# A 192-channel gating stage: z and output projection as 128 + 64 channels in array halves, with a second copy of the image

## The diff under test

z's contraction over 192 channels was two matmuls of 96 rows for each of three output groups. It becomes one matmul of 128 rows for each group, and then one of 64 rows: groups 0 and 1 take their 64 rows in the two row halves of the array, group 2 alone. For this the image is loaded a second time as 128 + 64 partitions, the 64 in both halves (`PIECES`), normed in place with a rearranged copy of the statistics; `wz` is loaded in the same layout. The output's 192 channels were two blocks of 96 columns of the array; they become one of 128 columns, and one of 64 columns in which each half of the array takes 256 of the 512 positions (`HALVES`). VectorE gathers the results back into blocks of 96 with four adds instead of two.

```diff
 SIDE = C - 128
+HALVES = ((0, slice(0, T // 2)), (SIDE, slice(T // 2, T)))
 PIECES = ((0, P, 0, 0, 0), (SIDE, P, 1, 0, P), (0, SIDE, 1, 1, 0), (0, SIDE, 1, 1, SIDE))
...
         elif step == "xn":
-            dve.wait_ge(at[X_IN[i]], 16)
-            if i >= 2:
-                dve.wait_ge(at["z_mm"], N2 * (i - 1))
+            dve.wait_ge(at[XN_IN[i]], 16 * len(PIECES))
...
+            blk = tokens(xn, i)
             for t in range(NH):
-                nc.vector.tensor_scalar(xn[i % 2][:, t, :], tokens(x, i)[:, t, :], m.gn_mean[:, t:t + 1],
-                                        m.gn_rstd[:, t:t + 1], ALU.subtract, ALU.mult).then_inc(at["xn_done"], 1)
+                nc.vector.tensor_scalar(blk[:, t, :], blk[:, t, :], stats[:, 0, t:t + 1], stats[:, 1, t:t + 1],
+                                        ALU.subtract, ALU.mult).then_inc(at["xn_done"], 1)
...
             pe.wait_ge(at["xn_done"], NH * (i + 1))
             if n >= 2:
                 pe.wait_ge(at["z_out"], n - 1)
-            for t in range(NH):
-                ins = nc.tensor.matmul(m.ps[:, Z + n % 2, :], wz[:, t, o * 128:(o + 1) * 128], xn[i % 2][:, t, :],
-                                       start=(t == 0), stop=(t == NH - 1))
-            ins.then_inc(at["z_mm"], 1)
+            blk = tokens(xn, i)
+            nc.tensor.matmul(m.ps[:, Z + n % 2, :], wz[:, 0, o * 128:(o + 1) * 128], blk[:, 0, :], start=True, stop=False)
+            sides = {0: (), 1: ((0, slice(0, SIDE)), (1, slice(SIDE, 128))), 2: ((2, slice(0, SIDE)),)}[o]
+            for v, rows in sides:
+                nc.tensor.matmul(m.ps[:, Z + (N2 * i + v) % 2, :], wz[rows, 1, v * 128:(v + 1) * 128], blk[rows, 1, :],
+                                 start=False, stop=True, tile_position=(rows.start, 0)).then_inc(at["z_mm"], 1)
         elif step == "out":
...
             for t in range(N2):
                 pe.wait_ge(at["gated"], N2 * i + t + 1)
-                ins = nc.tensor.matmul(m.ps[0:P, OUT + o, :], wo[:, t, o * P:(o + 1) * P], h[i % 2][:, t, :],
-                                       start=(t == 0), stop=(t == N2 - 1))
-            ins.then_inc(at["out_mm"], 1)
+                if o == 0:
+                    ins = nc.tensor.matmul(m.ps[:, OUT, :], wo[:, t, 0:128], h[i % 2][:, t, :], start=(t == 0), stop=(t == N2 - 1))
...
+                for side, half in HALVES:
+                    ins = nc.tensor.matmul(m.ps[side:side + SIDE, OUT + 1, half], wo[:, t, 128:128 + SIDE], h[i % 2][:, t, half],
+                                           start=(t == 0), stop=(t == N2 - 1), tile_position=(0, side))
...
     def out_vector(dve, at, i, step, c):
-        blk = tokens(x, i)[:, c, :]
-        nc.vector.tensor_tensor(blk, blk, m.ps[0:P, OUT + c, :], ALU.add).then_inc(at["summed"], 1)
-        dve.wait_ge(at["summed"], n + 1)
-        block_stats(m, blk, c, i)
+        blk = tokens(x, i)
+        if c == 0:
...
+            nc.vector.tensor_tensor(blk[:, 0, :], blk[:, 0, :], m.ps[0:P, OUT, :], ALU.add).then_inc(at["summed"], 1)
+            nc.vector.tensor_tensor(blk[SIDE:P, 1, :], m.ps[P:128, OUT, :], blk[SIDE:P, 1, :], ALU.add).then_inc(at["summed"], 1)
+            dve.wait_ge(at["summed"], 4 * i + 1)
+        else:
+            dve.wait_ge(at["out_mm"], 3 * (i + 1))
+            for side, half in HALVES:
+                nc.vector.tensor_tensor(blk[0:SIDE, 1, half], m.ps[side:side + SIDE, OUT + 1, half], blk[0:SIDE, 1, half],
+                                        ALU.add).then_inc(at["summed"], 1)
+            dve.wait_ge(at["summed"], 4 * (i + 1))
+        block_stats(m, blk[:, c, :], c, i)
...
+                for p0, p1, t, half, q0 in PIECES:
+                    sp.dma_start(tokens(xn, 0)[q0:q0 + p1 - p0, half, :], tokens(x1, 0)[p0:p1, t, :]).then_inc(at[XN_IN[0]], 16)
+                for p0, p1, t, half, q0 in PIECES:
+                    sp.dma_start(wz[q0:q0 + p1 - p0, half, :], a["in_proj_w"][t * P + p0:t * P + p1, D2:]).then_inc(at["wz_in"], 16)
                 sp.dma_start(tokens(x, 0), tokens(x1, 0)).then_inc(at[X_IN[0]], 16)
-                sp.dma_start(wz, a["in_proj_w"].rearrange("(t p) o -> p t o", p=P)[:, :, D2:]).then_inc(at["wz_in"], 16)
...
                 for i in range(1, NT):
+                    for p0, p1, t, half, q0 in PIECES:
+                        sp.dma_start(tokens(xn, i)[q0:q0 + p1 - p0, half, :], tokens(x1, i)[p0:p1, t, :]).then_inc(at[XN_IN[i]], 16)
                     sp.dma_start(tokens(x, i), tokens(x1, i)).then_inc(at[X_IN[i]], 16)
```

More of the change, by code:

```diff
@@ L2218, in finish_scan @@
     m.start(2)
-    wz = m.take(NH, D2, parts=P)
+    wz = m.take(NH, D2)
     wo = m.take(N2, C)
@@ L2222, in finish_scan @@
     ln = LayerNorm(m, N2, 128, cols[:, 0, :], cols[:, 1, :])
-    xn = [m.take(NH, T, parts=P) for _ in range(2)]
+    stats = m.take(2, NH)
+    xn = m.take(NH, L)
     assert m.top <= 6 * SLOT
@@ L2228, in finish_scan @@
     X_IN = [f"x_in_{i}" for i in range(NT)]
-    names = ["filled", *X_IN, "wz_in", "wo_in", "cols_in", "xn_done", "z_mm", "z_out", "gated", "out_mm", "summed"] + ln.names
+    XN_IN = [f"xn_in_{i}" for i in range(NT)]
+    names = ["filled", "stats_kept", *X_IN, *XN_IN, "wz_in", "wo_in", "cols_in", "xn_done", "z_mm", "z_out", "gated", "out_mm", "summed"] + ln.names
     MEAN, VAR, Z, OUT = (0, 2), (1, 3), 4, 6
@@ L2245, in norm_scalar @@
             if i >= 2:
-                act.wait_ge(at["out_mm"], NH * (i - 1))
+                act.wait_ge(at["out_mm"], 3 * (i - 1))
             ln.act_out(act, at, h[i % 2], i)
@@ L2268, in norm_vector @@
         elif step == "xn":
-            dve.wait_ge(at[X_IN[i]], 16)
-            if i >= 2:
-                dve.wait_ge(at["z_mm"], N2 * (i - 1))
+            dve.wait_ge(at[XN_IN[i]], 16 * len(PIECES))
+            if i == 0:
+                dve.wait_ge(at["stats_kept"], 2 * len(PIECES))
+            blk = tokens(xn, i)
             for t in range(NH):
-                nc.vector.tensor_scalar(xn[i % 2][:, t, :], tokens(x, i)[:, t, :], m.gn_mean[:, t:t + 1],
-                                        m.gn_rstd[:, t:t + 1], ALU.subtract, ALU.mult).then_inc(at["xn_done"], 1)
+                nc.vector.tensor_scalar(blk[:, t, :], blk[:, t, :], stats[:, 0, t:t + 1], stats[:, 1, t:t + 1],
+                                        ALU.subtract, ALU.mult).then_inc(at["xn_done"], 1)
     def norm_gpsimd(pool, at, i, step):
@@ L2285, in out_tensor @@
             if n == 0:
-                pe.wait_ge(at["wz_in"], 16)
+                pe.wait_ge(at["wz_in"], 16 * len(PIECES))
             pe.wait_ge(at["xn_done"], NH * (i + 1))
@@ L2289, in out_tensor @@
                 pe.wait_ge(at["z_out"], n - 1)
-            for t in range(NH):
-                ins = nc.tensor.matmul(m.ps[:, Z + n % 2, :], wz[:, t, o * 128:(o + 1) * 128], xn[i % 2][:, t, :],
-                                       start=(t == 0), stop=(t == NH - 1))
-            ins.then_inc(at["z_mm"], 1)
+            blk = tokens(xn, i)
[4 more added lines that the diff above has]
+                                 start=False, stop=True, tile_position=(rows.start, 0)).then_inc(at["z_mm"], 1)
         elif step == "out":
             if i == 0:
-                pe.wait_ge(at["wo_in"], 16)
+                pe.wait_ge(at["wo_in"], 48)
             else:
-                pe.wait_ge(at["summed"], NH * (i - 1) + o + 1)
+                pe.wait_ge(at["summed"], 4 * (i - 1) + 2 * (o + 1))
             for t in range(N2):
                 pe.wait_ge(at["gated"], N2 * i + t + 1)
-                ins = nc.tensor.matmul(m.ps[0:P, OUT + o, :], wo[:, t, o * P:(o + 1) * P], h[i % 2][:, t, :],
-                                       start=(t == 0), stop=(t == N2 - 1))
-            ins.then_inc(at["out_mm"], 1)
+                if o == 0:
+                    ins = nc.tensor.matmul(m.ps[:, OUT, :], wo[:, t, 0:128], h[i % 2][:, t, :], start=(t == 0), stop=(t == N2 - 1))
+                    if t == N2 - 1:
+                        ins.then_inc(at["out_mm"], 1)
+                    continue
+                for side, half in HALVES:
+                    ins = nc.tensor.matmul(m.ps[side:side + SIDE, OUT + 1, half], wo[:, t, 128:128 + SIDE], h[i % 2][:, t, half],
+                                           start=(t == 0), stop=(t == N2 - 1), tile_position=(0, side))
+                    if t == N2 - 1:
+                        ins.then_inc(at["out_mm"], 1)
     def out_scalar(act, at, i, step, o):
@@ L2317, in out_vector @@
     def out_vector(dve, at, i, step, c):
-        n = i * NH + c
-        dve.wait_ge(at["out_mm"], n + 1)
-        blk = tokens(x, i)[:, c, :]
-        nc.vector.tensor_tensor(blk, blk, m.ps[0:P, OUT + c, :], ALU.add).then_inc(at["summed"], 1)
-        dve.wait_ge(at["summed"], n + 1)
-        block_stats(m, blk, c, i)
+        blk = tokens(x, i)
+        if c == 0:
+            dve.wait_ge(at[X_IN[i]], 16)
+            dve.wait_ge(at["out_mm"], 3 * i + 1)
```

(15 more changed lines are left out.)

## What the kernel has to compute

```python
xz = einsum('bhwc,oc->bhwo', xn, in_proj_w)
xa, z = split(xz, 2, axis=-1)                  # z: 384 channels
...                                            # convolution and four scans of xa give y
y = layernorm(y) * out_norm_w + out_norm_b     # over the 384 channels
y = y * silu(z)
x = x + einsum('bhwd,cd->bhwc', y, out_proj_w) # back to 192 channels
```

## Where the time went without the edit

| | |
|---|---|
| median of 3 runs | 26121.35 us (26116.81 to 26125.41) |
| profiled execution | 26128.78 us, its span 26127.0 us |
| TensorE busy | 24017.7 us (92%) |
| VectorE busy | 22517.5 us (86%) |
| ScalarE busy | 21233.2 us (81%) |
| GpSimd busy | 20376.0 us (78%) |
| DMA moved | 988.41 MB, mean 38 GB/s |

### Its profile

How to read it: one execution, slowest core, us unless ns; L and a number is a source line. 1 busy time by engine, 2 the same in 40 slices (tenths; PEclk the granted TensorE clock), 3 DMA queues, 4 the chain that set the end, 5 groups by cost and what they waited for, 6 DMA issues and landing times. The chain is left out here.

```text
span 26127.0 us, 441298 instructions
## 1 busy us (share of the span) xinstructions
PE 24017.7 (92%) x150944; PEld 17761.7 (68%) x150944; DVE 22517.5 (86%) x22512; ACT 21233.2 (81%) x42120; POOL 20376.0 (78%) x13385
## 2 busy tenths in 40 slices
PE   8999989998899998999989998899988999889998
PEld 4688646886468864688646886468864688646886
DVE  6799867998679986799867998679986799867998
ACT  5799757997579975799757997589975899758997
POOL 3699846998369984699846998479983799837998
PEclk9999999999899999999999999999999999999999
DMA  0111101111011110111101111011110111101111
GB/s 9 36 51 51 43 7 36 51 51 44 6 36 51 51 44 7 36 51 51 44 6 37 51 51 44 6 37 51 51 44 6 37 51 51 44 5 38 51 51 44
DMA packets 663606, 988.41 MB, mean 38 GB/s; under 512 B 223520, under 2 KB 234656, under 8 KB 658080
## 3 DMA queue, kind: packets, MB, share of 16 engines
q1 hardware_dynamic: 661344, 959.54, 12.6%
HBM read 892.17 MB, written 67.11 MB: 37 GB/s over the span
## 5 line engine op out<-in xcount | busy, mean ns | idle before, releaser
L1475 DVE TENSOR_TENSOR_SCAN arena<-arena,ps 128x512 f32<-128x512 f32 x12288 | 14604.7, 1258 | 165.0 <-PE ps L1638 123.8
L1875 ACT ACTIVATE arena<-arena 128x512 f32<-128x512 f32 x12288 | 8415.5, 720 | 81.2 <-PE ps L1677 81.2
L2092 POOL TENSOR_TENSOR arena<-arena 128x1536 f32<-128x1536 f32 x2304 | 7982.1, 3477 | 9.0 <-ACT arena L1907 8.7
L1677 PE MATMUL ps<-ident,arena 128*128 128x128 f32 x49152 | 6598.3, 274 | 23.6 <-POOL arena L2092 10.2
L1677 PEld LDWEIGHTS ps<-ident,arena 128*128 128x128 f32 x49152 | 5589.3, 141 | 556.0 <-issue 435.5
L1630 PE MATMUL ps<-arena 128*128 128x128 f32 x24576 | 3191.6, 279 | 361.5 <-DVE arena L1475 361.0
L1630 PEld LDWEIGHTS ps<-arena 128*128 128x128 f32 x24576 | 2928.6, 192 | 669.8 <-DVE arena L1475 470.9
L1638 PE MATMUL ps<-ident,arena 128*128 128x128 f32 x18432 | 2657.9, 275 | 161.5 <-DVE arena L1475 156.1
L1638 PE MATMUL ps<-ident,scaled 128*128 128x128 f32 x18432 | 2620.4, 274 | 79.0 <-DVE arena L1475 77.7
L2092 POOL TENSOR_TENSOR arena<-arena,spare 128x1536 f32<-128x1536 f32 x768 | 2665.1, 3470 | 30.2 <-ACT arena L1907 15.8
L1638 PEld LDWEIGHTS ps<-ident,arena 128*128 128x128 f32 x18432 | 2093.6, 141 | 595.0 <-DVE arena L1475 406.0
(11 more groups left out here) (211 smaller groups left out, 37157.9 us busy)
## 6 DMA issues: line engine op xcount, KB each, us to landing
arena<-rows SPq DMA_DIRECT2D x2304, 256.0 KB, 3.1
spare<-rows SPq DMA_DIRECT2D x768, 256.0 KB, 3.1
arena<-x SPq DMA_DIRECT2D x18, 1536.0 KB, 12.5
x<-arena SPq DMA_DIRECT2D x16, 1536.0 KB, 10.7
arena<-x SPq DMA_DIRECT2D x64, 384.0 KB, 9.0
out<-arena SPq DMA_DIRECT2D x64, 384.0 KB, 3.0
rows<-xd SPq DMA_DIRECT2D x256, 64.0 KB, 1.6
arena<-L_conv_in_proj_w SPq DMA_DIRECT2D x24, 288.0 KB, 3.1
```

What stands on the lines that cost most here:

```text
L1475: nc.vector.tensor_tensor_scan(flip(states(b, n, t)), flip(states(b, n, t)), flip(bank(b, n, t)), carry[:, k, N2 * n + t:N2 * n + t + 1], ...
L1677: ins = nc.tensor.matmul(m.ps[:, t, j * 128:(j + 1) * 128], states(b, n, t)[:, j * 128:(j + 1) * 128], m.ident[:, :], start=(n == SUMS[t][ ...
L1875: nc.scalar.activation(states(b, n, t), delta[:, b % 2, t, :], ACT.Exp, scale=aneg[:, b // NT, t, n:n + 1]).then_inc(at["da_ready"], 1)
L2092: nc.gpsimd.tensor_tensor(out, out, each, ALU.mult).then_inc(at["hp_ready"], 1)
```

## Forecast, written ahead of the run

It took the loop GpSimd closes as the bound: idle time before the gate plus its own work, 13.26 us a tile. Later gates 24 us, head 10 us, tail some 3 us back: 31 us more, 26150 us (26105 to 26195).

## Measured

Run time stayed within half a per cent, up by 0.15%.

The changed kernel takes 26166.38 us (median of 20 runs, 26154.65 to 26176.71) against 26125.79 us (median of 20 runs) before: 40.6 us more, a ratio of 1.0015 with a 95% interval of 1.0009 to 1.002. The profiled execution's span is 26167.8 us, 40.8 us above the span before.

What follows compares the result with a forecast made beforehand.

Steps and rivals of the forecast that it cites:

- within 0.2%: Whole kernel: time within 0.2% of the kernel before, chance 0.61, against 0.11 faster and 0.28 slower.
- The sum of 31 us: Whole kernel, eight images: 24 us from later gates plus 10 us at the head, less some 3 us at the tail.
- the late first z group: Steady tile: first z group needs six passes, not four, moving silu and gate by 0.43 us a tile, 24 us.
- VectorE's extra add fits beside that later silu: Steady tile, VectorE: an extra add of about 0.67 us fits beside the delayed silu, so adds nothing to the sum.
- its strongest way to a slower kernel: Steady tile: extra adds push centring behind the later silu by another 0.6 us, 34 us more, near 26185 us.
- The earlier variance: Steady tile, TensorE: variance starts when its sum is ready, about 0.6 us sooner, but is not worth anything.
- silu waits for z: Steady tile: z ready at about 3065.05 us instead of 3064.2, past the table load's end at 3064.61 us.
- Head and tail: Stage's ends: four loads instead of one cost about 1.2 us more, 10 us in eight images; tail returns some 3.

## Looking back

### Why the prediction came out as it did

The prediction gave 26150 us (26105 to 26195) and called "within 0.2%" likeliest; measured were 26166.38 us, 0.15% more than before. The sum of 31 us was close to the 32.4 us that the stage lost over eight images, but not for the reasons given: its terms were off, and their errors cancelled by luck.

**Main cause.** A tile of the gating stage went from 13.25 to 14.14 us because the output's rearrangement gives VectorE one more add, of 32 partitions and 0.70 us, between its scaling and its centring of the next tile. VectorE has no gap there, and that stretch (2.15 us before, 3.10 after) lies in a loop with GpSimd: squares, gates and sum, then scaling, adds, statistics, norm, centring, ScalarE's squares, and GpSimd's squares again. Of the 0.95 us that the stretch grew by, the add itself is 0.73, from its start to the next instruction's; the rest was not followed up. With the first z group early and the add in place the tile stayed at 14.14 us; with the add moved into idle time as well it was 13.28 us and the kernel 26119.45 us, a ratio to before of 1.0 (0.999 to 1.0009). Moving the add alone gave 13.88 us, because the late first z group was the next limit.

**The step that failed: "VectorE's extra add fits beside that later silu".** It was weighed against the silu alone: silu 0.43 us later, so VectorE has that long. But the add is 0.70 us, and centring had no slack before (its first block ended at 3065.19 us, the silu that comes ahead of ScalarE's squares at 3065.23 us). The prediction named this as its strongest way to a slower kernel, but left it out of its sum. The rows of one tile before show how tight the stretch was: VectorE has no idle time in it from scaling to centring.

**The late first z group: right mechanism, wrong size and hidden.** Forecast was 0.43 us a tile, for two passes more. With the add out of the way it was worth 0.63 us (13.88 against 13.25). With z's 64-row parts run over all 128 rows, which counts those channels twice, the tile was 13.69 us (one run): 0.44 us for the passes, about 0.2 us for the step from 128 to 64 rows, which the sum had left out. In the changed kernel none of it showed by itself, as taking it away alone changed nothing.

The page "TensorEngine Tiling (Array Packing)" of the Trainium skill says under Key Properties that changing the tiling mode drains TensorE. The trace shows a pause there, as a drain would make: the first 64-row weight load starts 0.95 us after the one before it, where neighbours in the same shape are 0.43 us apart; about 0.2 us reached the tile.

**The earlier variance: it came, and was worth nothing, but not because silu waits for z.** In the kernel with the early first z group and the late add TensorE had less to do, the scaling started sooner (6.62 us after the gate for 7.11), silu waited for z no longer, and the tile was still 13.28 us. The scaling's end hangs on GpSimd's sum of the next tile: 1.14 us after it before, 1.15 us after it in the changed kernel and in the one with both edits. And the gate hangs on the scaling: ScalarE finishes the scaled tile, loads its table and runs the silu one straight after the other, before the change (to 3063.32, 3064.61 and 3065.23 us) as in the kernel with both edits. With the scaling's factor read from PSUM instead of SBUF the three multiplies took 1.88 us for 3.66, GpSimd's second sum 1.09 us for 1.42, and the tile fell from 14.14 to 13.55 us with every add in place; with the early z group and the late add besides it fell to 12.70 us and the kernel to 26100.53 us, a ratio of 0.9987 (0.9977 to 0.9996).

The page "SBUF — State Buffer" of the Trainium skill, under Who interferes with whom, says that a VectorE instruction with two SBUF inputs contends with a GpSimd instruction that reads SBUF, and calls the port pair that they share an exclusive lock. The trace agrees: in the changed kernel GpSimd's two sums end at 3061.28 and 3062.77 us, and ScalarE, which waits for each multiply, starts on the first at 3061.92 and on the second at 3063.36 us, 0.64 and 0.59 us later, about the length of one multiply, while three multiplies beside an idle GpSimd took 1.89 us together.

**Head and tail.** Four loads instead of one were put at 1.2 us an image; the first norm of the first image starts 4.10 us after its first load is issued, and it was 4.02 us: 0.08 us, and 0.28 us in the mean of eight images. The tail was put at 0.4 us saved an image (3 us in all) and saved 1.17 us. So the tiles cost 4.95 us an image where 3.0 were forecast, and head and tail together saved 0.9 us where 0.8 us more had been forecast.

### What to carry to other kernels

In a staged loop, follow every loop through the engines in the rows of one tile and look for waits in it, not only the one whose idle time the profile names: here two ran with 0.06 us or less to spare before the change, and an engine with 4 us of idle time a tile (VectorE) had none at all in the stretch that mattered. The time saved on the busiest engine showed in no tile here while the loop that closed it ran through the other three engines. Work that gathers results back after a change of layout belongs where its engine waits anyway; the same 0.70 us add cost 0.86 us a tile in one place of the list (14.14 against 13.28 us, with z early in both).

### What the runs showed of the hardware

- VectorE multiplies of two SBUF operands and GpSimd adds at the same time lengthen one another: three multiplies of 128x512 took 3.66 us beside GpSimd and 1.89 us beside an idle GpSimd in the first tile; with one operand in PSUM 1.88 us beside GpSimd. GpSimd's second add went from 1.42 to 1.09 us.
- An add over 32 partitions takes as long as one over 96 (0.70 and 0.68 us for 512 columns); over 64 partitions of 256 columns it took 0.42 us.
- Four 64-row passes in two row halves took 1.13 us, and twelve passes of 64 columns by 256 positions in two column halves 1.51 us, where six passes of 96 columns by 512 took 2.74 us. The gate came about 0.2 us later with z's side parts in 64-row halves than with them over all 128 rows (GpSimd idle for 4.79 us against 4.59 us, the latter in one run).
